# Paired key sums, two value buffers and token loads from ScalarE's queue in a two-layer kernel

## The chip, the cores and the metric

The kernel runs on the 8 cores of one Trainium2 chip. Each core computes one of 8 batch rows, with the same program and its own data. The time of a run is that of its slowest core, in device microseconds (us); runs of one kernel are summed up by their median.

## The reference, cut to what matters

Two layers, each an attention-like mixer and an expert network, on an input of 8 x 512 tokens x 256 channels. The change touches the first layer alone. Its mixer is a recurrence in both directions over the 512 tokens, for 16 heads of 16 keys and 16 values:

```python
def fwd_step(S, inp):
    rt, kt, vt, wt = inp
    S = jnp.exp(wt)[..., None] * S + kt[..., None] * vt[..., None, :]
    return (S, jnp.einsum('bhk,bhkv->bhv', rt, S))
...
y = (y_f + y_b).transpose(1, 0, 2, 3).reshape(B, T, D)
y = y * jax.nn.sigmoid(dx @ gate_w + gate_b)
...
return yn * g @ Wo
```

Here `S` is a 16 x 16 state of each head, and a weight `r` sums it over the keys. Beside it stands an expert network: each token goes to 2 of 8 experts, `silu(x W1) * (x W2)` times `W3`. The second layer has global and windowed attention and 16 experts.

## The kernel before, in words

**The loop.** The first layer's experts and its recurrence run in one loop of `STEPS` = 30 steps, two steps for each of `NJ` = 15 jobs. A job is one expert's 128 token slots: jobs 0 to 7 are the experts, 8 to 14 take what didn't fit, with weights gathered by index. An `up` step makes half of the hidden columns, `turn_hidden` turns them, `down` multiplies them back, and `copy_y` on ScalarE copies a job's output, which SP stores (`store_y`, L373). Weights have three buffers (`NW`); those of jobs 0 to 7 come through SP's queue, those of the later jobs from GpSimd's (`gather_weights`, L490), and a job without tokens moves no weights.

**The recurrence** is cut into `NG` = 16 groups: half `c` of the channels (128 rows, 8 heads x 16 keys) and `VQ` = 2 values each. For a group SP loads the two value rows, repeated over the 16 keys, with eight DMAs (`load_values`, L380). VectorE multiplies keys and values (`outer`, L692), scans forwards and backwards (`scan`, L702, four scans), adds the two (`sum_ways`, L717), weighs with `r` (`weigh`, L721). TensorE sums over the keys with a constant 0/1 matrix, in fp32, and writes 32 rows of bank 7 for each value (`sum_keys`, L1146): a group's two values lie in two of four row blocks of 32 (`rows, at = divmod(q + 8 * j, 4)`), so groups q and q + 4 together fill all four. There are `VR` = 3 buffers of values, two of products and two of sums (`fwd`).

**The order** is written out by hand. VectorE's work on a group is three pieces; four pieces run ahead of the loop and 44 over 28 steps. `SUM_STEPS` says in which step TensorE sums a group: the step after that in which the group is weighed, which is 0, 2, 4, 6, 7, 9, 11 and so on by twos to 27, and 28. Within a step TensorE does `up`, `turn_tokens`, `down`, `turn_hidden`, `sum_keys`. VectorE does the first piece, the product with silu (L689), then the other pieces.

**The queues.** SP goes through the same steps in order and waits at each item: a token tile (L371), then values (L388), up weights (L359), down weights (L364), a store (L375). It loads values for group n when the product of group n - 3 is made (`kv_made`). In step 15 it loads 1.5 MB of the second layer's down weights (L436). Token tiles (128 x 256) have three buffers. ScalarE's stream in a step: silu, `copy_y`, `copy_hidT`, `copy_xgT`. `copy_y` of job j waits until the store of job j - 2 has landed.

**Behind the loop** the half `c` = 1 of the recurrence is gated (`gate_y`), turned, normalized over the heads, turned back, scaled on ScalarE (`scale_back`, L974), multiplied by the gate (`gate_heads`, L762) and by `Wo` (`mixer_out`, L1170). GpSimd gathers the experts' outputs when all are stored (`gather_outputs`, L504), and VectorE adds all to the tokens (`residual`, `combine`). Between these ScalarE and VectorE split the second layer's up weights into two fp16 halves (`high_ffn1`, L966; `low_ffn1`, L821) from two staging buffers that lie in the value buffers.

Of the kernel before, what the change touches and what calls it, by code (L numbers as in the profile page):

```python
# [21 lines left out]
P = 128  # L22
CORES = 8
NB, T, D = 8, 512, 256
C2 = D // P
# [95 lines left out]
def layer_zero(nc, a, v_dram, xg_dram, yg_dram, keep):  # L121
    with ExitStack() as ctx:
# [11 lines left out]
        GROUPS = [(c, q) for c in range(C2) for q in range(K // VQ)]  # L134
        NG = len(GROUPS)
        VR = 3
# [77 lines left out]
        fwd = sb("fwd", [P, 2, VQ, T])  # L214
# [23 lines left out]
        ysel = fwd[:].rearrange("p i j t -> p (i j t)").rearrange("p (k t d) -> p k t d", k=2, d=D)  # L238
# [32 lines left out]
        stage1 = v_rep[:].rearrange("p i j t -> p (i j t)").rearrange("p (s n) -> p s n", s=2)  # L271
        FFN1 = [(a["ffn1_up"][:, n, c], keep["up_h"][:, n, c], keep["up_l"][:, n, c]) for n in range(2) for c in range(C2)]
        assert stage1.shape[2] == MT1 * P
# [53 lines left out]
        def _(sp):  # L327
# [63 lines left out]
            def load_ffn1(i):  # L391
                if i == 0:
                    sp.wait_ge(kv_made, NG)
                if i >= 2:
                    sp.wait_ge(ffn1_l_made, i - 1)
                sp.dma_start(stage1[:, i % 2], FFN1[i][0]).then_inc(stage1_in[i % 2], 16)
# [19 lines left out]
            for s in range(STEPS + 2):  # L416
                j, odd = divmod(s + 7, 2)
                if odd == 0 and 3 < j < NJ:
                    load_tokens(j)
# [24 lines left out]
        def _(pool):  # L444
# [59 lines left out]
            def gather_outputs():  # L504
                pool.wait_ge(y_ps, NG)
# [26 lines left out]
        def _(dve):  # L532
# [169 lines left out]
            def scan(n, some):  # L702
                c, q = GROUPS[n]
                dve.wait_ge(kv_made, n + 1)
                if n >= 2:
                    dve.wait_ge(y_ps, n - 1)
# [4 lines left out]
                for j in some:  # L711
                    dve.tensor_tensor_scan(fwd[:, n % 2, j, :], w[:, c, :], kv[:, n % 2, j, :], 0.0,  # L712
# [4 lines left out]
            def sum_ways(n):  # L717
                dve.wait_ge(scanned, 2 * VQ * (n + 1))
                dve.tensor_tensor(fwd[:, n % 2], fwd[:, n % 2], bwd[:], ALU.add).then_inc(summed, 1)  # L719

            def weigh(n):  # L721
# [4 lines left out]
                dve.tensor_tensor(fwd[:, n % 2], fwd[:, n % 2],  # L726
# [3 lines left out]
            def gate_y(c):  # L730
                dve.wait_ge(y_ps, (c + 1) * (K // VQ))
# [89 lines left out]
            def low_ffn1(i):  # L821
                dve.wait_ge(ffn1_h_made, i + 1)
                dve.tensor_tensor(FFN1[i][2], stage1[:, i % 2], FFN1[i][1], ALU.subtract).then_inc(ffn1_l_made, 1)
# [39 lines left out]
        def _(act):  # L863
# [28 lines left out]
            def copy_xgT(j):  # L892
# [5 lines left out]
                act.activation(xgT[:, j % 2].rearrange("p c n -> p (c n)"), bank[6][:, D:2 * D], ACT.Copy).then_inc(xgT_out, 1)  # L898

# [66 lines left out]
            def high_ffn1(i):  # L966
                act.wait_ge(stage1_in[i % 2], 16 * (i // 2 + 1))
                act.activation(FFN1[i][1], stage1[:, i % 2], ACT.Copy).then_inc(ffn1_h_made, 1)
# [10 lines left out]
            for s in range(STEPS + 2):  # L979
# [9 lines left out]
                if s == 0:  # L989
                    copy_xgT(1)  # L990
# [1128 lines left out]
```

## Time and profile before

| what | us |
|---|---|
| median of 3 runs | 396.54 |
| the 3 runs | 396.54, 396.44, 419.86 |
| the profiled execution, its time | 392.81 |
| its span (slowest core, core 7) | 391.1 |
| spans of the 8 cores | 385.2 to 391.1 |
| TensorE matmul busy on core 7 | 338.8 (87%) |
| VectorE busy | 284.9 (73%) |
| ScalarE busy | 152.5 (39%) |
| GpSimd busy | 69.4 (18%) |

The span runs from a core's first to its last instruction. Times in the rows below are microseconds from the span's start, of one profiled execution, on the core that is named. PE is TensorE, PEld its weight loads, DVE VectorE, ACT ScalarE, POOL GpSimd, SP SyncE; a q behind a name is the engine's queue of issues. A bracket at the end of a row gives the idle time before it and what ended it. The DMA share is the mean busy share of 16 DMA engines.

### The profile page before, as it was taken

Reading aid. Unit: us, or ns where it says so; the run is one execution under the profiler, and the core shown is the slowest. Engines: PE = TensorE matmul, PEld = TensorE weight load, DVE = VectorE, ACT = ScalarE, POOL = GpSimd, SP = SyncE. Lnnn points to the kernel's source line nnn. Section 1 sums busy time; section 2 is a strip of 40 time slices with the busy share of each in tenths; the row PEclk is TensorE's granted clock in tenths of the full one; section 3 lists DMA queues with packets and bytes.
Section 4 is the critical chain, followed back from the end, with each engine's and each line's share of the span. In section 5 each row is a group of like instructions: output and inputs, shape, how many; then the busy total and the mean of one; then the engine's idle time right before and its main releaser. Section 6 shows DMA issues by size and latency. Waiting matters only on the chain. (4 is left out here: it accounts for less than half of the span.)

```text
span 391.1 us, 5488 instructions; the slowest of 8 cores (385.2 to 391.1 us)
## 1 busy us (share of the span) xinstructions
PE 338.8 (87%) x1928; PEld 205.9 (53%) x1928; DVE 284.9 (73%) x453; ACT 152.5 (39%) x303; POOL 69.4 (18%) x75
## 2 busy tenths in 40 slices
PE   0795748999999988999999580899899999998996
PEld 0522213666666656666666360464444447776675
DVE  3899979999788996899994677499974342194112
ACT  1354443222222221222223540553775562547751
POOL 3372650000001220223510054310000000300000
PEclk9999887999999998999999956699999999999999
DMA  6997779899999999992007821000000000000001
GB/s 150 268 263 256 172 153 235 213 259 313 270 303 297 291 312 317 317 280 74 15 14 259 278 62 60 0 2 1 2 0 3 0 2 0 2 0 2 3 2 55
DMA packets 20860, 53.80 MB, mean 138 GB/s; under 512 B 7184, under 2 KB 11952, under 8 KB 19168
## 3 DMA queue, kind: packets, MB, share of 16 engines
q1 hardware_dynamic: 17616, 42.09, 39.2%
q0 software_dynamic: 2784, 11.02, 8.9%
q10 hardware_dynamic: 432, 0.34, 0.3%
q8 instruction: 16, 0.26, 0.3%
q14 instruction: 12, 0.10, 0.1%
HBM read 54.08 MB, written 6.03 MB: 154 GB/s over the span
## 5 line engine op out<-in xcount | busy, mean ns | idle before, releaser
L1101 PE MATMUL b_bank<-b_up_w,b_xgT 128*128 128x384 f32 (+2 forms) x300 | 80.6, 416 | 0.6 <-ACT b_xgT L898 0.6
L1101 PEld LDWEIGHTS b_bank<-b_up_w,b_xgT 128*128 128x128 f32 x300 | 52.6, 191 | 31.7 <-issue 13.5
L1134 PE MATMUL b_bank<-b_down_w,b_work 128*128 128x256 f32 x180 | 48.7, 400 | 1.2 <-ACT b_work L889 1.2
L1685 ACT ACTIVATE b_prob<-b_bank 128x384 f32<-128x384 f32 (+1 forms) x72 | 35.4, 542 | 14.5 <-PE b_bank L1867 14.3
L882 ACT ACTIVATE b_work<-b_bank 128x384 f32<-128x384 f32 (+1 forms) x30 | 13.9, 464 | 66.7 <-PE b_bank L1101 65.0
L712 DVE TENSOR_TENSOR_SCAN b_fwd<-consts,b_kv 128x512 f32<-128x512 f32 x32 | 38.8, 1213 | 0.0
L714 DVE TENSOR_TENSOR_SCAN b_bwd<-b_kv,consts 128x511 f32<-128x511 f32 x32 | 38.3, 1196 | 0.0
L1134 PEld LDWEIGHTS b_bank<-b_down_w,b_work 128*128 128x128 f32 x180 | 31.1, 192 | 10.3 <-issue 5.8
L1764 PE MATMUL b_bank<-b_xh,ffn 128*128 128x512 f16 x96 | 30.4, 379 | 0.0
L1863 PE MATMUL b_bank<-b_qT,b_kz 96*128 96x192 f16 (+4 forms) x128 | 27.3, 273 | 2.2 <-ACT b_prob L1685 2.0
L1019 PE MATMUL b_bank<-b_work 128*128 128x512 f16 x66 | 19.6, 455 | 10.9 <-ACT consts L929 7.5
L889 ACT ACTIVATE b_work<-b_bank 128x384 f32<-128x384 f32 x30 | 14.7, 490 | 25.6 <-PE b_bank L1112 17.6
L1867 PE MATMUL b_bank<-consts 128*128 128x128 bf16 (+1 forms) x128 | 23.9, 230 | 0.0
L689 DVE TENSOR_TENSOR b_work<-b_work,b_bank 128x384 f32<-128x384 f32 (+1 forms) x30 | 15.2, 507 | 11.8 <-ACT b_work L882 11.8
L494 POOL DMA_INDIRECT b_up_w<-in_ffn_up,b_weight_row x7 | 11.2, 1602 | 67.1 <-PE b_bank L1101 65.5
L1817 PE MATMUL b_bank<-ffn,b_hid 128*128 128x256 f32 x96 | 22.7, 382 | 0.0
L699 DVE TENSOR_TENSOR b_kv<-consts,b_v_rep 128x1024 f32<-128x1024 f32 x16 | 21.2, 1324 | 0.0
L1863 PEld LDWEIGHTS b_bank<-b_qT,b_kz 96*128 96x128 f16 x128 | 12.3, 97 | 16.4 <-ACT b_prob L1685 11.1
L1879 PE MATMUL b_bank<-b_prob,b_v 128*32 128x64 f32 (+5 forms) x352 | 20.1, 325 | 0.4 <-ACT b_prob L1685 0.2
L1557 DVE RECIPROCAL b_den<-b_bank 128x16 f32<-128x16 f32 x8 | 2.1, 258 | 24.4 <-PE b_bank L1893 24.4
L499 POOL DMA_INDIRECT b_down_w<-in_ffn_down,b_weight_row x7 | 10.2, 1462 | 53.6 <-PE b_bank L1134 53.6
L719 DVE TENSOR_TENSOR b_fwd<-b_fwd,b_bwd 128x1024 f32<-128x1024 f32 x16 | 19.5, 1220 | 0.2
(256 smaller groups left out, 563.5 us busy)
## 6 DMA issues: line engine op xcount, KB each, us to landing
b_up_w<-in_ffn_up SPq DMA_DIRECT2D x8, 1408.0 KB, 13.8
b_v_rep<-scratch_v SPq DMA_DIRECT2D x128, 64.0 KB
b_down_w<-in_ffn_down SPq DMA_DIRECT2D x8, 768.0 KB, 14.7
b_v_rep<-in_ffn_up SPq DMA_DIRECT2D x4, 768.0 KB, 5.3
b_xg<-scratch_xg SPq DMA_DIRECT2D x15, 128.0 KB
scratch_yg<-b_work SPq DMA_DIRECT2D x15, 128.0 KB
scratch_xg<-b_bwd SPq DMA_DIRECT2D x1, 1536.0 KB, 12.3
ffn<-in_ffn_down SPq DMA_DIRECT2D x1, 1536.0 KB
```

Of the source, the lines that this page charges most:

```text
L699: dve.tensor_tensor(kv[:, n % 2], k[:, c].rearrange("p (o t) -> p o t", o=1).broadcast_to([P, VQ, T]), v_rep[:, n % VR], ALU.mult).then_in ...
L712: dve.tensor_tensor_scan(fwd[:, n % 2, j, :], w[:, c, :], kv[:, n % 2, j, :], 0.0, ALU.mult, ALU.add).then_inc(scanned, 1)
L714: dve.tensor_tensor_scan(bwd[:, j, T - 2::-1], kv[:, n % 2, j, T - 1:0:-1], w[:, c, T - 1:0:-1], 0.0, ALU.add, ALU.mult).then_inc(scanned, 1)
L1019: ins = pe.matmul(ps, ww, vv, start=first and n == 0, stop=last and n == 2)
L1101: ins = pe.matmul(ps[:, to:to + size], xgT[:, j % 2, c], up_w[:, j % NW, c, first:first + size], start=c == 0, stop=c == C2 - 1)
L1134: ins = pe.matmul(bank[6][:, 0:D], hidT[0:size, j % 2, m], down_w[0:size, j % NW, m], start=m == 0, stop=m == HT0 - 1)
L1685: act.activation(prob[i % 2][:, heads[0]:heads[0] + len(heads), 0:width], src, ACT.Exp, scale=0.25).then_inc(s["exp_out"], 1)
L1764: ins = pe.matmul(ps, w, v, start=first and n == 0, stop=last and n == 2)
L1817: ins = pe.matmul(bank[4 + t // 2][:, t % 2 * D:t % 2 * D + D], hid[:, m, cols], down1[:, m], start=n == 0, stop=n == MT1 - 1)
L1863: pe.matmul(ps, kz[0:R6, h, i * P:(i + 1) * P], qT[0:R6, 2 * j + h // 2, start:start + width], start=True, stop=False)
L1867: ins = pe.matmul(ps[:, 0:masked], identb, mask[:, 0:masked], start=False, stop=True)
L1879: ins = pe.matmul(bank[2][32 * h:32 * h + 32, lo:hi], v1[:, i, h], prob[i % 2][:, h, lo - start:hi - start], start=i == 0, stop=hi == T an ...
```

## The change

- Groups are taken in the order 0, 4, 1, 5, 2, 6, 3, 7 of each half, and one call sums two neighbours: four matmuls to four row blocks. There are 8 calls, in the steps of the second group of each pair: 2, 6, 9, 13, 17, 21, 25, 28.
- The sums get three buffers (`FW` = 3), the values two (`VR` = 2). A load of values for group n now waits for the product of group n - 2. Group 2's load moves from before the loop to its first step.
- Token tiles from the fifth on are loaded by ScalarE, right after the copy that frees the buffer; SP no longer loads them.
- The second staging buffer moves to the product buffers, and its first load waits for the last scan.
- Behind the loop the third `high_ffn1` goes behind `scale_back`, so the last `copy_y` and `scale_back` come ahead of it; the third `low_ffn1` goes behind `gate_heads`.

```diff
-        GROUPS = [(c, q) for c in range(C2) for q in range(K // VQ)]
+        GROUPS = [(c, q) for c in range(C2) for m in range(K // VQ // 2) for q in (m, m + K // VQ // 2)]
-        VR = 3
+        VR = 2
+        FW = 3
...
-        stage1 = v_rep[:].rearrange("p i j t -> p (i j t)").rearrange("p (s n) -> p s n", s=2)
+        stage1 = [x.rearrange("p i j t -> p (i j t)")[:, 0:MT1 * P] for x in (v_rep[:], kv[:])]
...
+                if i == 1:
+                    sp.wait_ge(scanned, 2 * VQ * NG)
...
-                j, odd = divmod(s + 7, 2)
-                if odd == 0 and 3 < j < NJ:
-                    load_tokens(j)
...
                 if s == step_of(3 * NG - 4) + 1:
                     load_ffn1(0)
+                if s == step_of(3 * NG - 2) + 1:
                     load_ffn1(1)
...
-                if n >= 2:
-                    dve.wait_ge(y_ps, n - 1)
+                if n >= FW:
+                    dve.wait_ge(y_ps, (n - FW) // 2 + 1)
...
-            low_ffn1(2)
             for c in range(C2):
                 gate_heads(c)
+            low_ffn1(2)
             low_ffn1(3)
...
+            def load_more_tokens(j):
+                if j < NJ:
+                    act.wait_ge(xgT_ps, j - 2)
+                    act.dma_start(xg[:, j % 3], xg_dram[j * P:(j + 1) * P, :]).then_inc(xg_in[j % 3], 16)
...
                 if s == 0:
                     copy_xgT(1)
+                    load_more_tokens(4)
                 if s % 2 and (s + 3) // 2 < NJ:
                     copy_xgT((s + 3) // 2)
+                    load_more_tokens((s + 3) // 2 + 3)
...
-                    high_ffn1(2)
             for c in range(C2):
                 scale_back(c)
+            high_ffn1(2)
             high_ffn1(3)
...
-            def sum_keys(n):
-
-                c, q = GROUPS[n]
-                pe.wait_ge(weighed, n + 1)
-                if q == 0 and c:
-                    pe.wait_ge(y_made, c)
-                for j in range(VQ):
-                    rows, at = divmod(q + j * (K // VQ), 4)
-                    ins = pe.matmul(bank[7][32 * rows:32 * rows + 32], key_sum[:, KEPT - HC * at:KEPT - HC * at + 32],
-                                    fwd[:, n % 2, j], start=at == 0, stop=at == 3)
+            def sum_keys(pair):
+                pe.wait_ge(weighed, 2 * pair + 2)
+                if pair == NG // 4:
+                    pe.wait_ge(y_made, 1)
+                for n in (2 * pair, 2 * pair + 1):
+                    for j in range(VQ):
+                        rows, at = divmod(GROUPS[n][1] + j * (K // VQ), 4)
+                        ins = pe.matmul(bank[7][32 * rows:32 * rows + 32], key_sum[:, KEPT - HC * at:KEPT - HC * at + 32],
+                                        fwd[:, n % FW, j], start=at == 0, stop=at == 3)
                 ins.then_inc(y_ps, 1)
...
-                for n in range(NG - 1):
-                    if s == SUM_STEPS[n]:
-                        sum_keys(n)
+                for pair in range(NG // 2 - 1):
+                    if s == SUM_STEPS[2 * pair + 1]:
+                        sum_keys(pair)
```

## Rows read from the trace of the kernel before

**Rows 1.** Comparison of the cores: span, mean granted TensorE clock.
```profile
core 2: 388.1 us, clock 0.951
...
core 5: 390.4 us, clock 0.951
...
core 7: 391.1 us, clock 0.952
```

**Rows 2.** Busy time by stretch, core 5: PE, PEld, DVE, ACT, POOL, clock, DMA.
```profile
120.00:140.00 20.00, 20.00 (x89) 13.10 (x89) 18.84 (x21) 5.13 (x12) 3.56 (x3) 1.00 1.03 302
140.00:160.00 20.00, 20.00 (x92) 13.09 (x91) 19.02 (x20) 5.64 (x15) 5.96 (x4) 1.00 0.99 300
```

**Rows 3.** Timeline of TensorE, core 7: start, length, line, shapes, records.
```profile
101.98 1.05 PE L1154 MATMUL b_bank<-b_fwd,b_key_sum 128*32 128x512 f32 x4
102.97 2.85 PE L1101 MATMUL b_bank<-b_up_w,b_xgT 128*128 128x384 f32 x8
...
112.93 2.85 PE L1101 MATMUL b_bank<-b_up_w,b_xgT 128*128 128x384 f32 x8
...
281.62 1.06 PE L1879 MATMUL b_bank<-b_prob,b_v 128*32 128x512 f32 x8
282.62 0.34 PE L1863 MATMUL b_bank<-b_qT,b_kz 96*128 96x384 f16 x1
```

**Rows 4.** Waits between 60 and 210 us, core 5, then (last row) core 2.
```profile
DVE b_work L689 <- ACT b_work L882: 7.9, 7, 2.1
...
ACT b_work L904 <- DMA scratch_yg<-b_work: 3.0, 1, 3.0
...
PEld b_bank L1101 <- DMA b_up_w<-in_ffn_up,b_weight_row: 0.8, 1, 0.8
...
DVE b_work L689 <- ACT b_work L882: 5.8, 6, 1.9
```

**Rows 5.** Timelines of VectorE and TensorE, core 5: groups 10 and 12, the end.
```profile
144.78 1.22 DVE L699 TENSOR_TENSOR b_kv<-consts,b_v_rep 128x1024 f32<-128x1024 f32 x1
...
163.53 1.22 DVE L699 TENSOR_TENSOR b_kv<-consts,b_v_rep 128x1024 f32<-128x1024 f32 x1
...
205.19 0.56 DVE L689 TENSOR_TENSOR b_work<-b_work,b_bank 128x384 f32<-128x384 f32 x1 [1.94 <-ACT b_work L882]
...
204.56 1.05 PE L1154 MATMUL b_bank<-b_fwd,b_key_sum 128*32 128x512 f32 x4
```

**Rows 6.** SP's issues, core 5; landing of L436; DMA queues, 160 to 170 us.
```profile
141.49 0.52 SPq L436 DMA_DIRECT2D ffn<-in_ffn_down  x1
...
146.02 3.82 SPq L388 DMA_DIRECT2D b_v_rep<-scratch_v  x8
...
DMA to landing us min/median/max: 18.4/18.4/18.4
...
q0 software_dynamic: 355, 2.59, 81.3%
q1 hardware_dynamic: 377, 0.59, 20.6%
```

**Rows 7.** A token tile on core 7: SP's issue, TensorE's wait; an issue of ScalarE.
```profile
135.00 0.43 SPq L371 DMA_DIRECT2D b_xg<-scratch_xg  x1
...
147.81 0.41 PE L1143 MATMUL b_bank<-ident,b_xg 128*128 128x128 f32 x2 [2.16 <-issue]
...
0.82 0.41 ACTq L864 DMA_DIRECT2D x_tok<-in_x  x1
```

**Rows 8.** Behind the loop, core 5; last row TensorE on core 7.
```profile
221.76 1.48 ACT L968 ACTIVATE ffn<-b_v_rep 128x1536 f16<-128x1536 f32 x1 [2.53 <-DMA b_v_rep<-in_ffn_up]
...
225.78 5.43 PE L1173 MATMUL b_bank<-b_rwkv_wo,b_y 128*128 128x256 f32 x16 [3.22 <-DVE b_y L764]
...
235.64 1.07 DVE L787 SCALAR_TENSOR_TENSOR x_tok<-b_fwd,b_w_sel,x_tok 128x256 f32<-128x256 f32 x2 [0.95 <-DMA b_fwd<-scratch_yg,b_slot_id]
...
228.66 6.24 PE L1173 MATMUL b_bank<-b_rwkv_wo,b_y 128*128 128x256 f32 x16 [1.00 <-DVE b_y L764]
```

More of the change, by code:

```diff
@@ L213, in layer_zero @@
         kv = sb("kv", [P, 2, VQ, T])
-        fwd = sb("fwd", [P, 2, VQ, T])
+        fwd = sb("fwd", [P, FW, VQ, T])
         bwd = sb("bwd", [P, VQ, T])
@@ L236, in layer_zero @@
         y_sq = tw[:].rearrange("p (n d) -> p n d", d=K)
-        ysel = fwd[:].rearrange("p i j t -> p (i j t)").rearrange("p (k t d) -> p k t d", k=2, d=D)
+        ysel = fwd[:, 0:2].rearrange("p i j t -> p (i j t)").rearrange("p (k t d) -> p k t d", k=2, d=D)
         def pair_of(high, low, c):
@@ L393, in load_ffn1 @@
                     sp.wait_ge(kv_made, NG)
+                if i == 1:
+                    sp.wait_ge(scanned, 2 * VQ * NG)
                 if i >= 2:
                     sp.wait_ge(ffn1_l_made, i - 1)
-                sp.dma_start(stage1[:, i % 2], FFN1[i][0]).then_inc(stage1_in[i % 2], 16)
+                sp.dma_start(stage1[i % 2], FFN1[i][0]).then_inc(stage1_in[i % 2], 16)
             def load_consts1():
@@ L504, in gather_outputs @@
             def gather_outputs():
-                pool.wait_ge(y_ps, NG)
+                pool.wait_ge(y_ps, NG // 2)
                 for n in range(2):
@@ L711, in scan @@
                 for j in some:
-                    dve.tensor_tensor_scan(fwd[:, n % 2, j, :], w[:, c, :], kv[:, n % 2, j, :], 0.0,
+                    dve.tensor_tensor_scan(fwd[:, n % FW, j, :], w[:, c, :], kv[:, n % 2, j, :], 0.0,
                                            ALU.mult, ALU.add).then_inc(scanned, 1)
@@ L718, in sum_ways @@
                 dve.wait_ge(scanned, 2 * VQ * (n + 1))
-                dve.tensor_tensor(fwd[:, n % 2], fwd[:, n % 2], bwd[:], ALU.add).then_inc(summed, 1)
+                dve.tensor_tensor(fwd[:, n % FW], fwd[:, n % FW], bwd[:], ALU.add).then_inc(summed, 1)
             def weigh(n):
@@ L725, in weigh @@
                 dve.wait_ge(unit_out, unit_end["r"] - 1 + c)
-                dve.tensor_tensor(fwd[:, n % 2], fwd[:, n % 2],
+                dve.tensor_tensor(fwd[:, n % FW], fwd[:, n % FW],
                                   r[:, c].rearrange("p (o t) -> p o t", o=1).broadcast_to([P, VQ, T]), ALU.mult)\
@@ L730, in gate_y @@
             def gate_y(c):
-                dve.wait_ge(y_ps, (c + 1) * (K // VQ))
+                dve.wait_ge(y_ps, (c + 1) * (K // VQ) // 2)
                 dve.scalar_tensor_tensor(y[:, c], gate[:, c], 1.0, bank[7][:], ALU.add, ALU.mult).then_inc(y_made, 1)
@@ L822, in low_ffn1 @@
                 dve.wait_ge(ffn1_h_made, i + 1)
-                dve.tensor_tensor(FFN1[i][2], stage1[:, i % 2], FFN1[i][1], ALU.subtract).then_inc(ffn1_l_made, 1)
+                dve.tensor_tensor(FFN1[i][2], stage1[i % 2], FFN1[i][1], ALU.subtract).then_inc(ffn1_l_made, 1)
             for q in range(AHEAD):
@@ L967, in high_ffn1 @@
                 act.wait_ge(stage1_in[i % 2], 16 * (i // 2 + 1))
-                act.activation(FFN1[i][1], stage1[:, i % 2], ACT.Copy).then_inc(ffn1_h_made, 1)
+                act.activation(FFN1[i][1], stage1[i % 2], ACT.Copy).then_inc(ffn1_h_made, 1)
             def copy_y_half(c, tiles, ps):
@@ L1197, in _ @@
                 if s == SCAN_STEPS:
-                    sum_keys(NG - 1)
+                    sum_keys(NG // 2 - 1)
                 if s == SCAN_STEPS + 1:
```

1 line of the change is left out of this document (removed).

## The prediction

> **What bounds the kernel now.** I read the comparison of the cores first. The time is that of the slowest core, and two cores end almost together: core 7 at 391.1 us and core 5 at 390.4, with core 2 at 388.1 [rows 1]. Whatever helps core 7 alone is worth 0.7 us. The profiled execution took 392.81 us, 1.7 more than its span of 391.1. The median of the runs shown is 396.54, 3.7 above the profiled one. I work on the spans and add the difference to 396.5.
>
> The change sits in the loop of 30 steps of the first layer (about 64 to 217 us of the span) and in the stage behind it (to 244 us). The busy times by stretch, on core 5, show TensorE at 20.00 of 20 us in the loop, VectorE at 18.84 and 19.02 (from 120 to 160 us), and the 16 DMA engines at a share of 1.03 and 0.99 [rows 2]. So three things are full at once, and the question is which one is left when TensorE gets lighter. The timelines and waits of core 5 answer it.
>
> **Part 1, key sums in four blocks.** Before, one group's call issues two matmuls to two row blocks. The next work starts 0.99 us after it (101.98 to 102.97) [rows 3]. The attention of the second layer issues the form that the change will use: four matmuls of the same tile, 128x32 weights and 512 columns, into four row blocks (eight records, where the sums had four). It takes 1.00 us (281.62 to 282.62) [rows 3]. So four blocks cost what two cost. Sixteen calls of 0.99 become eight of 1.00: 15.8 - 8.0 = 7.8 us of TensorE's work goes. Bounds: 0 (if nothing overlaps; the count of instructions is the same, so no loss) and 7.9 (if a pair costs just the 0.99 of a group). I take 7.8, as the rows are of the same shape. A job of two steps, 9.96 us now (102.97 to 112.93), would take about 9.5.
>
> The call comes one group later for the first group of each pair. Its sum buffer stays occupied longer, hence three of them. VectorE's scan of group n now waits for the pair that held its buffer; by the step numbers that pair's call stands a step or more ahead of the scan in every case (closest: pair 1 at the end of step 6, the scan of group 5 in step 7). Cost 0; if that cover were gone, the price would be one call, 1.0 us.
>
> What VectorE allows: on core 5 it waited 7.9 us for silu results between 60 and 210 us [rows 4], 1.94 of them after the last group [rows 5]. So its work can end 6.0 us sooner at most. The last call follows the last weighing at once (now it comes at 204.56, 1.31 after 203.25) [rows 5], which adds 1.2. Ceiling from VectorE: 7.2 us on core 5.
>
> **Part 2, value buffers cut from three to two.** This is the price. The load for group n is issued when the product of group n-2 has been formed, no longer n-3. Look at core 5: the product of group 10 ends at 146.0 (144.78 + 1.22). SP then issues eight value loads at 146.02, which before were for group 13, and after are for group 12 [rows 5, 6]. On the same queue, just ahead, lies the 1.5 MB load of the second layer's weights (141.49), which lands 18.4 us after its issue, at 159.9 [rows 6]. Behind it come a token tile and the values, 0.13 + 0.52 = 0.65 MB. Between 160 and 170 us SP's queue moved 0.59 MB while the gathered weights of the other queue took 81.3% of the engines [rows 6]. At that rate the values land at 159.9 + 11.0 = 170.9. Were the queue alone, at the 302 GB/s of the loop [rows 2], it would be 162.1. I take 168, nearer to the row of that very stretch. Group 12's product starts at 163.53 now [rows 5], so it would start 4.5 us later than now. VectorE then has 203.25 - 163.53 - 0.4 = 39.3 us of work to the last weighing, and ends at 207.3. The call comes at 207.4 against 204.56: **2.8 us later**. With the 162.1 there is no delay from it, and with 170.9 it is 5.7 us.
>
> Do earlier requests bring earlier landings? All of them are made by TensorE's and VectorE's progress, which could be 4 us ahead there. But the engines' share is already full, so the same bytes end at the same time, and what comes sooner for one queue comes later for another. Two rows agree. TensorE's weight load already waited 0.8 us for a gathered matrix on core 5, and ScalarE's copy of an expert output waited 3.0 us for the store two jobs back [rows 4]. A faster TensorE meets both waits sooner and gains little from them. Early groups are covered worse than now by one group, about 9 us; group 2's values are asked for after the first token tile is turned. I give that 0 to 2 us, hidden by the later waits of VectorE.
>
> **Part 3, token tiles from ScalarE's queue.** On core 7 a tile issued at 135.00 on SP held TensorE until 147.81, with 2.16 us of idle time [rows 7]. From ScalarE the eleven loads leave as soon as the buffer is free, 5 steps ahead where it was 3. Issue costs 0.41 us on that engine [rows 7], 11 times 0.41 = 4.5 us, in the pauses in which it waits for TensorE's up matmuls, so 0 on the path; in the open it would be at most 4.5. Core 7 gains the stall back, core 5 has none. What is late next on core 7 is group 12's values again: its loop gains only some 1 to 2 us, and I put it at 389.2. SP loses the loads; the weights, value loads and stores that stood behind them there go out up to 0.5 us sooner.
>
> The token tile took 12.8 us on SP's queue [rows 7], far more than its 128 KB need at 302 GB/s. That is the backlog ahead of it. The Trainium skill, "DMA: Bandwidth & Descriptors", section "Issuing engines are not separate DMA queues", holds that spreading transfers over several issuers saves only the time of issuing, as the same engines serve all. By that rule the stall on core 7 stays. The sum is the same with it, as group 12's values are later than the stall; but in rival 1 core 7 would end at 383.3 in place of 381.1, behind core 2, for 388.7 in place of 388.4, and its chance to pass 2% falls from a half to a third. No run so far shows which holds.
>
> **Part 4, the stage behind the loop.** On core 5 ScalarE waited 2.53 us for a staged load, ran the 1.48 us copy, and only then copied the last output and scaled the normalized heads. TensorE's output product stood 3.22 us idle [rows 8]. With the copy moved behind, that idle time falls to about the 1.00 of core 7 [rows 8]: 2.2 gained. The product itself ran 5.43 us on core 5 and 6.24 on core 7, so I give 0.8 back. The last output is copied 4.0 us sooner (2.53 + 1.48), so the gathers start sooner and the 0.95 us wait of the sums [rows 8] goes. The two staged copies then run behind, beside TensorE's product, 0. The first staged load lies in a value buffer as before; the second now lies in a product buffer and waits for the last scan, which has ended when SP comes to it: 0. Sum on core 5: 2.2 - 0.8 + 0.95 = 2.4 gained. Bounds 0 to 4.
>
> **The sum.** Core 5: 390.4 + 2.8 - 2.4 = 390.8. Core 7: 389.2. The slowest core goes from 391.1 to 390.8, that is 0.3 less: 396.5 - 0.3 = **396.2 us**. The ends of part 2 (2.9 less, 2.9 more) and of part 4 (2.4 worse, 1.6 better) give 391.5 to 401.5 for this case.
>
> **Rivals.**
> 1. The transfers give way, and VectorE is the bound. For: TensorE's 7.8 us are real, and the share is the time that packets took, not bytes, and may have room left in it. Against: the 0.8 us wait on gathered weights. Core 5: 390.4 - 7.2 - 2.4 = 380.8. Core 7: 391.1 - 7.8 - 2.2 = 381.1. Core 2 has only 5.8 us of such waits [rows 4], of which I take 1.9 to lie behind the last group, as on core 5: 388.1 - 3.9 - 1.2 = 383.0, then the slowest. 391.1 - 383.0 = 8.1, and 396.5 - 8.1 = 388.4, 2.0% less.
> 2. Half way: group 12's values land by about 163, and TensorE is held only by the gathered weights. The loop gains some 1.5 to 2 us on core 5 and the stage behind it 2.4: 392.5.
> 3. Slower: a value load takes longer than the two groups that it now has. The point is 17.5 us (146.0 to 163.5); above it every pair of groups waits for the load. The load issued at 146.02 would take 22 us with my 168. If that held for the five groups from 9 to 13, each group would lose (22 - 17.5) / 2 = 2.3 us, 11.3 in all, less 2.4 behind the loop: 396.5 + 8.9 = 405.4. For: the share is full from 120 to 160 us [rows 2]. Against: only the loads behind the 1.5 MB one are known to be so slow.
> 4. The four blocks don't overlap here, because the weights change between records: TensorE keeps its work, the values still hold group 12, and only part 4 gains: 396.
>
> **How the numbers follow.** The forecast 0.46, rival 1 0.14, rival 2 0.29, rival 3 0.06, rival 4 0.05. A difference of 2% (7.9 us) is about what a measurement of this kernel can tell from no change. Faster by over 2%: 0.10 (rival 1's better half and the tail of rival 2). Slower: 0.05 (most of rival 3). Within: 0.85. The range from 388.0 to 401.5 leaves out rival 3 and a good part of rival 1.
>
> **What would show it.** Part 1: eight calls of eight records, about 1.0 us each. Part 2: VectorE's product of group 12 waits for value loads for several microseconds on core 5, at 160 to 170 us. TensorE shows gaps in 150 to 205 us, where it has none now. Part 3: no wait on token tiles. Part 4: the copy of the last output comes right behind the square root, and the gathers some 3 us sooner after it on core 5. It is wrong if VectorE never waits for values and the last call comes at 200 us or sooner on core 5.

## The result and the profile after

The changed kernel is slower: 404.96 us, median of 6 runs (403.61 to 430.14), against 395.59 for the kernel before (6 runs, 391.07 to 419.86). The ratio is 1.0231, with a 95% interval of 1.0165 to 1.0298. So it is slower beyond the noise; whether by more than 2 per cent the interval leaves open. The profiled execution took 403.79 us. In some executions the cores of one die ran longer at a lower clock, and the ratios leave these out: that of the change rests on two of its six runs, 403.79 and 403.61 us.

First the cores. The last one is now core 3, which was among the first before (385.4 us), and the spread has grown from 6 to 16 us.

```profile
core 0: 386.2 us, clock 0.951
...
core 3: 402.1 us, clock 0.941
...
core 5: 395.2 us, clock 0.940
...
core 7: 399.7 us, clock 0.935
```

Next the busy time by stretch, in the order TensorE, its weight loads, VectorE, ScalarE, GpSimd, clock, DMA share, GB/s: core 5, which [rows 2] showed, and then core 3.

```profile
120.00:140.00 20.00, 20.00 (x98) 13.95 (x97) 19.67 (x21) 5.03 (x12) 4.55 (x4) 1.00 1.01 305
140.00:160.00 20.00, 16.72 (x75) 10.86 (x74) 12.66 (x13) 3.91 (x11) 3.89 (x4) 0.91 1.00 304
160.00:180.00 20.00, 15.38 (x53) 8.84 (x52) 13.51 (x17) 3.78 (x10) 3.78 (x3) 0.76 0.73 185
```

```profile
160.00:180.00 20.00, 11.44 (x54) 8.13 (x52) 8.68 (x9) 3.07 (x8) 4.50 (x4) 0.87 0.93 308
180.00:200.00 20.00, 17.64 (x75) 11.16 (x76) 19.86 (x24) 4.70 (x11) 3.61 (x2) 0.87 0.27 83
```

From 140 us on, VectorE is no longer full (12.66 of 20 us on core 5, 19.02 before), and TensorE isn't either, while the DMA engines are as full as before up to 160 us (1.00, 0.99 before). On core 3 that lasts until 180 us. Then the DMA share drops to 0.27 and VectorE is full again. The compute engines wait for transfers. Which ones, the waits between 60 and 225 us say: first core 5 (60 to 210 us, to be laid beside [rows 4]), then core 3.

```profile
DVE b_kv L699 <- DMA b_v_rep<-scratch_v: 14.5, 4, 6.3
ACT b_work L909 <- DMA scratch_yg<-b_work: 12.6, 4, 4.9
```

```profile
ACT b_work L909 <- DMA scratch_yg<-b_work: 23.0, 4, 11.2
DVE b_kv L699 <- DMA b_v_rep<-scratch_v: 20.7, 5, 11.3
```

VectorE's product (L699) waits for value loads: 14.5 us on core 5 and 20.7 on core 3, where the kernel before had no such wait. ScalarE's copy of an output waits for stores for 12.6 and 23.0 us, against 3.0 on core 5 before. The timelines place these waits. Here is core 5: VectorE's products of groups 8, 10, 11 and 12, and among them SP's issues of the loads for groups 10, 11 and 12 and of the 1.5 MB load (L436).

```profile
121.78 1.23 DVE L699 TENSOR_TENSOR b_kv<-consts,b_v_rep 128x1024 f32<-128x1024 f32 x1
...
123.03 4.59 SPq L388 DMA_DIRECT2D b_v_rep<-scratch_v  x8
...
131.44 3.79 SPq L388 DMA_DIRECT2D b_v_rep<-scratch_v  x8
...
136.47 0.46 SPq L436 DMA_DIRECT2D ffn<-in_ffn_down  x1
...
142.55 1.23 DVE L699 TENSOR_TENSOR b_kv<-consts,b_v_rep 128x1024 f32<-128x1024 f32 x1 [2.81 <-DMA b_v_rep<-scratch_v]
...
143.80 4.07 SPq L388 DMA_DIRECT2D b_v_rep<-scratch_v  x8
...
156.26 1.22 DVE L699 TENSOR_TENSOR b_kv<-consts,b_v_rep 128x1024 f32<-128x1024 f32 x1 [4.75 <-DMA b_v_rep<-scratch_v]
...
171.53 1.23 DVE L699 TENSOR_TENSOR b_kv<-consts,b_v_rep 128x1024 f32<-128x1024 f32 x1 [6.32 <-DMA b_v_rep<-scratch_v]
```

And core 3, from the product of group 8 to that of group 13:

```profile
124.14 1.22 DVE L699 TENSOR_TENSOR b_kv<-consts,b_v_rep 128x1024 f32<-128x1024 f32 x1
...
125.39 4.60 SPq L388 DMA_DIRECT2D b_v_rep<-scratch_v  x8
...
134.85 3.54 SPq L388 DMA_DIRECT2D b_v_rep<-scratch_v  x8
...
142.08 0.69 SPq L436 DMA_DIRECT2D ffn<-in_ffn_down  x1
...
147.82 1.23 DVE L699 TENSOR_TENSOR b_kv<-consts,b_v_rep 128x1024 f32<-128x1024 f32 x1 [4.66 <-DMA b_v_rep<-scratch_v]
...
149.07 4.75 SPq L388 DMA_DIRECT2D b_v_rep<-scratch_v  x8
...
158.76 1.22 DVE L699 TENSOR_TENSOR b_kv<-consts,b_v_rep 128x1024 f32<-128x1024 f32 x1 [1.98 <-DMA b_v_rep<-scratch_v]
...
179.00 1.23 DVE L699 TENSOR_TENSOR b_kv<-consts,b_v_rep 128x1024 f32<-128x1024 f32 x1 [11.28 <-DMA b_v_rep<-scratch_v]
...
190.71 1.22 DVE L699 TENSOR_TENSOR b_kv<-consts,b_v_rep 128x1024 f32<-128x1024 f32 x1
```

The view of line 436 gives the time from its issue to its landing, first on core 5, then on core 3:

```profile
DMA to landing us min/median/max: 31.5/31.5/31.5
```

```profile
DMA to landing us min/median/max: 29.7/29.7/29.7
```

Since each of these products began when its values had landed, the time from the first issue to the product is the time of the load:

| load of group | core 5: issued, product, time | core 3: issued, product, time |
|---|---|---|
| 10 | 123.03, 142.55, 19.5 | 125.39, 147.82, 22.4 |
| 11 | 131.44, 156.26, 24.8 | 134.85, 158.76, 23.9 |
| 12 | 143.80, 171.53, 27.7 | 149.07, 179.00, 29.9 |

With two buffers a load has the time of two groups, about 17.5 us. All six took longer. Core 3 made the product of group 12 at 160.46 before and at 179.00 now, 18.5 us later, and its span grew by 16.7. Here are the products of groups 8, 12 and 13 in the kernel before.

```profile
123.83 1.22 DVE L699 TENSOR_TENSOR b_kv<-consts,b_v_rep 128x1024 f32<-128x1024 f32 x1
...
160.46 1.22 DVE L699 TENSOR_TENSOR b_kv<-consts,b_v_rep 128x1024 f32<-128x1024 f32 x1
...
172.17 1.22 DVE L699 TENSOR_TENSOR b_kv<-consts,b_v_rep 128x1024 f32<-128x1024 f32 x1
```

The granted TensorE clock of core 3 fell in this stretch, where TensorE stood idle (0.87 from 160 to 200 us), but that added nothing to the delay: from group 12 to group 13 VectorE took 11.7 us in both kernels (179.00 to 190.71, 160.46 to 172.17).

The rows that answer to [rows 3] and [rows 8] are those of core 5: the last call, the last copy of an output, its store, the output product, the first gather.

```profile
210.82 1.06 PE L1160 MATMUL b_bank<-b_fwd,b_key_sum 128*32 128x512 f32 x8 [1.84 <-DVE b_fwd L726]
211.82 1.56 PE L1141 MATMUL b_bank<-b_down_w,b_work 128*128 128x256 f32 x6
...
225.42 0.36 ACT L909 ACTIVATE b_work<-b_bank 128x256 f32<-128x256 f32 x1
...
225.81 0.33 SPq L375 DMA_DIRECT2D scratch_yg<-b_work  x1
...
229.67 6.42 PE L1179 MATMUL b_bank<-b_rwkv_wo,b_y 128*128 128x256 f32 x16 [0.83 <-DVE b_y L764]
...
231.16 2.50 POOL L510 DMA_INDIRECT b_fwd<-scratch_yg,b_slot_id  x1 [32.21 <-DMA scratch_yg<-b_work]
```

A call of eight records takes 1.00 us (210.82 to 211.82), as forecast. The output product waits 0.83 us, 3.22 before. The copy comes 14.6 us after the last call, against 18.6 before (223.15 - 204.56), so 4.0 sooner. But the gathers begin 5.7 us after the copy, against 2.8 before (225.99 - 223.15).

### The profile page after: what moved, and what is told of

It reads as the page before. It is cut to its first block and busy times, and to the rows that moved or that the text cites. A ratio compares the mean times of both kernels' runs of the same rounds, so it can differ in the third digit from the quotient of the medians.

```text
span 402.1 us, 5488 instructions; the slowest of 8 cores (386.2 to 402.1 us)
## 1 busy us (share of the span) xinstructions
PE 333.1 (83%) x1928; PEld 205.2 (51%) x1928; DVE 283.9 (71%) x453; ACT 152.5 (38%) x303; POOL 68.4 (17%) x75
## 5 line engine op out<-in xcount | busy, mean ns | idle before, releaser
L1691 ACT ACTIVATE b_prob<-b_bank 128x384 f32<-128x384 f32 (+1 forms) x72 | 35.4, 541 | 14.5 <-PE b_bank L1873 14.3
L1141 PEld LDWEIGHTS b_bank<-b_down_w,b_work 128*128 128x128 f32 x180 | 31.4, 194 | 10.4 <-issue 5.8
L699 DVE TENSOR_TENSOR b_kv<-consts,b_v_rep 128x1024 f32<-128x1024 f32 x16 | 21.2, 1326 | 20.7 <-DMA b_v_rep<-scratch_v 20.7
L1119 PE MATMUL b_bank<-ident,b_work 128*128 128x128 f32 x90 | 16.4, 294 | 15.6 <-DVE b_work L689 15.6
L889 ACT ACTIVATE b_work<-b_bank 128x384 f32<-128x384 f32 x30 | 14.7, 490 | 31.1 <-PE b_bank L1119 26.6
L1026 PE MATMUL b_bank<-b_work 128*128 128x512 f16 x66 | 18.7, 437 | 9.0 <-ACT consts L934 5.7
L1873 PE MATMUL b_bank<-consts 128*128 128x128 bf16 (+1 forms) x128 | 23.9, 230 | 0.0
L1119 PEld LDWEIGHTS b_bank<-ident,b_work 128*128 128x128 f32 x90 | 10.3, 141 | 23.0 <-DVE b_work L689 17.8
L499 POOL DMA_INDIRECT b_down_w<-in_ffn_down,b_weight_row x7 | 10.2, 1463 | 65.7 <-PE b_bank L1141 65.7
L494 POOL DMA_INDIRECT b_up_w<-in_ffn_up,b_weight_row x7 | 9.6, 1375 | 65.0 <-PE b_bank L1108 63.4
L1869 PEld LDWEIGHTS b_bank<-b_qT,b_kz 96*128 96x128 f16 x128 | 12.3, 97 | 16.4 <-ACT b_prob L1691 11.1
L719 DVE TENSOR_TENSOR b_fwd<-b_fwd,b_bwd 128x1024 f32<-128x1024 f32 x16 | 19.5, 1221 | 0.2
## 6 DMA issues: line engine op xcount, KB each, us to landing
ffn<-in_ffn_down SPq DMA_DIRECT2D x1, 1536.0 KB, 29.7
```

What stands on the lines that cost most here:

```text
L699: dve.tensor_tensor(kv[:, n % 2], k[:, c].rearrange("p (o t) -> p o t", o=1).broadcast_to([P, VQ, T]), v_rep[:, n % VR], ALU.mult).then_in ...
L1119: ins = pe.transpose(bank[4 + half][0:size, m * P:(m + 1) * P], prod[:, half, m * P:m * P + size], ident[:])
L1141: ins = pe.matmul(bank[6][:, 0:D], hidT[0:size, j % 2, m], down_w[0:size, j % NW, m], start=m == 0, stop=m == HT0 - 1)
L1691: act.activation(prob[i % 2][:, heads[0]:heads[0] + len(heads), 0:width], src, ACT.Exp, scale=0.25).then_inc(s["exp_out"], 1)
L1869: pe.matmul(ps, kz[0:R6, h, i * P:(i + 1) * P], qT[0:R6, 2 * j + h // 2, start:start + width], start=True, stop=False)
L1873: ins = pe.matmul(ps[:, 0:masked], identb, mask[:, 0:masked], start=False, stop=True)
```

## The experiments

Four theories were tried. Q: the third value buffer is the price. T: the token tiles on a second queue are. S: the paired calls hold up VectorE or TensorE. P: the paired calls do free TensorE, and late transfers take that back (V is its rival: they free nothing that counts). Most runs put one part back, or ease the transfers, and so each names what it starts from. Ratios are to the kernel before, measured beside each. Waits are those between 60 and 210 us.

**e1: the change, with three value buffers.**

```diff
-        VR = 2
+        VR = 3
```

> The changed kernel with three value buffers again (VR = 3), all else as changed. Theory Q (the loss is the third buffer: with two, a group's values are asked for one group later and wait behind the full DMA queues): on core 3 VectorE's product (20.7 us of waits on value loads in the changed kernel) waits under 2 us in all after 60 us, the store waits of ScalarE (23.0 us there) fall to under 8, and the time is 386 to 393 us, at or below the kernel before. Theory T (token tiles on a second queue take the engines' time from the values): the waits stay above 10 us and the time above 400. Theory S (the paired calls hold VectorE's scans or TensorE): the same, above 400, with waits of the scans on the calls.

Measured: 1.0019 (0.9969 to 1.0070). Nearly the whole loss is gone with this one number, as Q says; T and S fall as main causes of it. The waits on values went on six cores; cores 3 and 5 kept 4.9 and 2.5 us. Two of Q's numbers missed: the time is not below the kernel before, and ScalarE's waits for stores stayed at 12.8 to 20.9 us a core. Cores 1 and 2 ended at 381.2 us; cores 3 and 4, whose waits follow, at 393.7 and 392.4.

```profile
ACT b_work L909 <- DMA scratch_yg<-b_work: 17.2, 3, 7.4
DVE b_kv L699 <- DMA b_v_rep<-scratch_v: 4.9, 1, 4.9
```

```profile
ACT b_work L909 <- DMA scratch_yg<-b_work: 14.7, 2, 8.5
DVE b_work L689 <- ACT b_work L882: 9.7, 4, 4.4
PE b_bank L1150 <- ACT b_xgT L898: 7.6, 2, 5.6
```

The second set (core 4) shows how a late store spreads: ScalarE stands at the copy, the tokens' copy and silu behind it come late, and TensorE and VectorE wait for those.

**e2: the kernel before, with two value buffers alone.**

```diff
-        VR = 3
+        VR = 2
-        stage1 = v_rep[:].rearrange("p i j t -> p (i j t)").rearrange("p (s n) -> p s n", s=2)
+        stage1 = [x.rearrange("p i j t -> p (i j t)")[:, 0:MT1 * P] for x in (v_rep[:], kv[:])]
```

> The kernel before with two value buffers alone (the second staging buffer moves to the product buffers, as in the change). Theory Q: slower than before by 7 to 15 us, 402 to 410, with VectorE's product waiting 10 us or more on value loads on cores 3 and 7, most of it for group 12. Theories T and S: as before, 392 to 398.

Measured: 398.53 us, 1.0113 (1.0016 to 1.0210). The waits came where Q puts them, 10.2 us on core 3 and, in the row below, 12.5 on core 7. The price is smaller than Q's range: about half of what the buffer costs with the paired calls (1.0231 against 1.0019).

```profile
DVE b_kv L701 <- DMA b_v_rep<-scratch_v: 12.5, 3, 9.9
```

**e3: the change, with the 1.5 MB load in step 24.**

```diff
-                if s == 15:
+                if s == 24:
                     sp.dma_start(keep["down1"], a["ffn1_down"]).then_inc(consts1_in, 16)
```

> The changed kernel with the 1.5 MB load of the second layer's down weights in step 24 in place of step 15, behind the last value load on SP's queue. Theory Q: the values of groups 12 and 13 no longer lie behind it; the wait for group 12 on core 3 falls from 11.3 us to under 4, the sum of such waits there from 20.7 to under 9, and the time to 391 to 398. If the gathered weights alone make the values late, the waits stay above 15 us and the time above 401. Theory T: above 401 as well.

Measured: 397.00 us, 1.0073 (1.0039 to 1.0108), in Q's range of times. On core 3 the waits on values fell from 20.7 to 7.3 us, the longest from 11.3 to 3.5. On the other cores 8.1 to 12.8 us remained, so the 1.5 MB load is most of the loss on the slowest core but not the only thing ahead of the values.

**e4: the change, with token tiles back on SP.**

```diff
             for s in range(STEPS + 2):
+                j, odd = divmod(s + 7, 2)
+                if odd == 0 and 3 < j < NJ:
+                    load_tokens(j)
...
-                    load_more_tokens(4)
...
-                    load_more_tokens((s + 3) // 2 + 3)
```

> The changed kernel with the token tiles back on SP's queue. Theory Q: the values stay late, the time is 401 to 411 (token tiles now wait in the same queue too, so up to some us more). Theory T: the values come in time and the time is 392 to 397. Theory S: 403 to 406, as the changed kernel.

Measured: 400.46 us, 1.0161 (1.0085 to 1.0236), its interval across that of the change, the time half a microsecond under Q's range. The values stay late (17.7 us on core 3, 18.1 on core 6), which is Q. The store waits did fall, to 0 to 8.9 us a core, but TensorE now stood at token tiles on every core (10.8 us on core 3). So moving the tokens changes which wait appears, and little of the time hangs on it.

**e5 and e6: three value buffers and tokens on SP; then the late load too.** The edits are those of e1, e4 and e3.

> The changed kernel with three value buffers and the token tiles back on SP's queue: what is left of the change is the paired calls and the stage behind the loop. Theory Q+T (two prices, one for the third buffer, one for the token tiles on a second queue, both paid as lateness on SP's queue): ScalarE's waits for stores, 12.8 to 20.9 us on each core with three buffers and tokens from ScalarE, fall under 6, and the time is 1 to 2 per cent below the kernel before. Theory Q alone: store waits as before this edit, time within 1 per cent of the kernel before.

> The same, with the 1.5 MB load of down weights in step 24 in place of step 15. If the DMA engines' backlog is what binds the slowest cores: all cores end within 384 of their span, no wait on values or stores over 3 us, and the time is 2 per cent or more below the kernel before. If VectorE binds with three buffers anyway: as the run without this edit, within 0.5 per cent.

Measured: e5 1.0056 (1.0021 to 1.0091), e6 391.49 us, 0.9945 (0.9912 to 0.9979). The hoped-for 1 to 2 per cent of e5 didn't come. The store waits did shrink, to 1.6 to 7.4 us on cores 0 to 3, but there TensorE stood at token tiles for 2.3 to 5.0 us, so one wait was traded for another, as in e4. e6 misses both forecasts: it is better than e5 by 1.1 per cent and no 2 per cent below the kernel before. Its core 0 had no wait on any transfer and ended at 378.2 us; the other seven waited 5.9 to 13.8 us for stores, five of them 3.2 to 4.0 us for token tiles too, and ended at 382.5 to 389.4.

**e7 and e8: the kernel before, with token tiles from ScalarE alone, and with the late load alone.**

> The kernel before with the token tiles from ScalarE's queue alone. Theory T: ScalarE's waits for stores rise from 0 to 5.6 us a core to over 8 on most cores, and the time rises by 0.5 to 1.5 per cent. Without T: the token waits on cores 3 and 7 (2.4 and 2.2 us) go, and the time is the same or up to 0.5 per cent less.

> The kernel before with the 1.5 MB load in step 24 alone. If the backlog of the DMA engines costs the kernel before anything: the waits on token tiles (cores 3, 7), stores (3.0 to 5.6 us on cores 3, 5, 6, 7) and gathered weights (0.8) go, core 7 ends some 4 us sooner, and the time is 0.5 to 1 per cent less. If it was all hidden: the same.

Measured: e7 0.9995 (0.9953 to 1.0037), e8 391.44 us, 0.9953 (0.9919 to 0.9988). T falls: the waits for stores are at most 5.4 us, and the move of the tokens costs and gains nothing that can be told, though the waits on token tiles (2.4 us on core 3, 2.2 on core 7) went. The late load alone takes away every wait on a transfer in the loop, and is worth half a per cent.

**e9 and e10: four output buffers, with the paired calls (on e6) and without them (on e8).**

```diff
-        ysb = carve(4 * GATE + 2 * HT0 * P, 2 * D, "p (i n) -> p i n", i=2)
+        YB = 4
+        ysb = carve(4 * GATE + 2 * HT0 * P, YB * D, "p (i n) -> p i n", i=YB)
...
-                if j >= 2:
-                    act.wait_ge(y_stored[j % 2], 16 * (j // 2))
+                if j >= YB:
+                    act.wait_ge(y_stored[j % YB], 16 * (j // YB))
```

> Three value buffers, token tiles on SP's queue, the 1.5 MB load in step 24 (the run of 0.9945), and four output buffers in place of two, so that the copy of an output waits for the store four jobs back. Theory P (the paired calls do free 7.8 us of TensorE, and ScalarE's wait for stores, 5.9 to 13.8 us on seven cores there, takes it back): no wait for stores over 1 us, all cores near the 378.2 of the one core that had no such wait, the time 2 to 3 per cent below the kernel before. Theory V (the paired calls free nothing, VectorE or the DMA engines bind anyway): within 0.5 per cent of 0.9945.

> The kernel before with the 1.5 MB load in step 24 and four output buffers. It had no waits for stores left with the load alone, so the time is as there, 0.993 to 0.998. Theory P: the last run is 2 per cent or more faster than this one, which is what the paired calls and the stage behind the loop are worth. Theory V: the two are the same.

Measured: e9 391.14 us, 0.9928 (0.9882 to 0.9973); e10 391.97 us, 0.9956 (0.9923 to 0.9990). e9 has the lowest ratio of the kernels that compute the whole result, ahead of both that the case began with, but not by P's 2 per cent, and not measurably ahead of e10. In the time, then, V's forecast came out. The store waits went. TensorE stood at token tiles (L1152) on all cores, 2.8 to 8.0 us, the longest on core 6. The profile names no releaser for it, but the instruction is the one that turns the loaded tile.

```profile
PE b_bank L1152 <- issue: 8.0, 2, 7.1
```

**e11: the change, with four output buffers alone** (the edit of e9).

> The changed kernel with four output buffers alone. If the values are the price (theory Q), VectorE's waits on value loads stay at 8 to 20 us a core and the time above 1.015, though ScalarE's waits for stores (8.5 to 23.0 us) go. If the store waits were the price: at or below 1.005.

Measured: 401.12 us, 1.0183 (1.0113 to 1.0253). The store waits went, the waits on values stayed (15.1 us on core 3, in the row below, 17.8 on core 6), and so did the loss. The stores were a companion, not the cause of the loss.

```profile
DVE b_kv L700 <- DMA b_v_rep<-scratch_v: 15.1, 4, 8.6
```

**e12: the kernel before, with the new order behind the loop alone.**

```diff
-            low_ffn1(2)
             for c in range(C2):
                 gate_heads(c)
+            low_ffn1(2)
...
-                    high_ffn1(2)
             for c in range(C2):
                 scale_back(c)
+            high_ffn1(2)
```

> The kernel before with the order behind the loop alone (the third staged copy behind the scaling, the third low half behind the gates). By the prediction's part 4: core 5's idle 3.2 us ahead of the output product falls to about 1, and the time is 0.3 to 0.6 per cent less. If the gathers set the end of that stage, which begin when the last store has landed behind the second layer's constants on SP's queue: no gain, 0.998 to 1.002.

Measured: 0.9974 (0.9927 to 1.0022): between the two forecasts, and no gain that can be told from none. Core 5's wait ahead of the output product fell to 0.83 us there too.

**e13, e14 and e15: the late load and four output buffers, with the whole change but three value buffers; with the whole change; and with the kernel before and its tokens on ScalarE.**

> The whole change (token tiles from ScalarE too), with three value buffers, the 1.5 MB load in step 24 and four output buffers. The run without the token move kept waits of TensorE on token tiles, 2.8 to 8.0 us a core. Theory P: these go, no wait on a transfer over 1 us is left on most cores, the cores end near 378 to 384 and the time is 1.5 to 3 per cent below the kernel before. Theory V: 0.990 to 0.996, as the runs with the late load.

> The same with the two value buffers of the change. Theory Q: VectorE waits 5 to 12 us a core on value loads, and the time is 1 to 2 per cent above the run with three, at 0.998 to 1.008. If two buffers are enough once the 1.5 MB load and the stores are out of the way: the same as with three.

> The kernel before with the same three edits of transfers (token tiles from ScalarE, the 1.5 MB load in step 24, four output buffers), without the paired calls and the stage behind the loop. Both theories: 0.993 to 0.998, bound by TensorE's 9.96 us a job and VectorE. Its distance to the run with the paired calls and three value buffers is what these are worth when no transfer is late: 1.5 to 2.5 per cent by theory P, under 0.5 by theory V.

Measured: e13 391.26 and 391.75 us, two runs and so no interval, where the kernel before had 392.9; e14 400.52 us, 1.0147 (1.0077 to 1.0216); e15 392.42 us, 0.9967 (0.9929 to 1.0006). e14 settles Q: even with the 1.5 MB load and the stores out of the way, two buffers leave VectorE 7.6 to 14.5 us of waits on values on every core, and cost nearly 2 per cent against e13. That is more than Q's range of 0.998 to 1.008. e13's time is close to V's forecast again, 0.4 per cent below the kernel before and level with e15. What P says shows only core by core. Here are five cores of e13.

```profile
core 0: 389.4 us, clock 0.947
core 1: 380.3 us, clock 0.946
core 2: 380.6 us, clock 0.955
...
core 6: 377.8 us, clock 0.959
core 7: 388.3 us, clock 0.942
```

Cores 1, 2 and 6 had no wait on a transfer between 60 and 210 us, and end at 377.8 to 380.6. In e8, where no core had one but the calls were the old ones, the cores ended at 383.3 to 389.1, with a median of 387.3; in e15, with e13's transfers and the old calls, cores 1, 2 and 6 ended at 390.1, 387.1 and 387.0. So in these executions the paired calls and the stage behind the loop are worth 6 to 10 us to a core whose transfers are in time. Averaged over all cores of two runs of e13 and ten of e15, the gain is smaller, 3.2 us (384.6, 387.8), and for the slowest core of each run it is 0.6 us (389.7, 390.3). Core 7 of e13 still waited 5.2 us for values, and core 0 stood 8.6 us at its down products, in two pauses for which the profile names no releaser. The time is that of these cores.

```profile
PE b_bank L1142 <- issue: 8.6, 2, 6.8
```

```profile
DVE b_kv L700 <- DMA b_v_rep<-scratch_v: 5.2, 2, 4.1
```

**e16, e17 and e18: half the bytes of each later value load, in the kernel before, in the change, and in the change with three buffers.**

```diff
-                    sp.dma_start(v_rep[h * K:(h + 1) * K, n % VR],
-                                 src[h].rearrange("(o j) t -> o j t", o=1).broadcast_to([K, VQ, T]))...
+                    some = VQ if n < VR else VQ // 2
+                    sp.dma_start(v_rep[h * K:(h + 1) * K, n % VR, 0:some],
+                                 src[h][0:some].rearrange("(o j) t -> o j t", o=1).broadcast_to([K, some, T]))...
```

These three kernels leave out one of the two value rows of each later group, so their result is not that of the reference; they serve for their times alone.

> The kernel before with every value load from the fourth group on moving one of its two value rows (the other row of the buffer keeps what an earlier group left, so the recurrence is computed on old values there; all else, instructions and waits, is the same): 3.4 MB less of some 31 to 35 that a core moves from 60 to 180 us. The waits on transfers go; bound by TensorE's job: 0.985 to 0.997.

> The changed kernel with the same (3.7 MB less). If what made two value buffers slow is the DMA engines' backlog, the value loads now land in time: VectorE's waits on them fall from 8.5 to 20.7 us a core to under 4, and the time is 0.97 to 0.985, clearly below the kernel before with half values, as the paired calls are then worth their 7 us. If two buffers are too few whatever the load (the time of one load as such): waits above 6 us a core, at or above 1.0.

> The changed kernel with three value buffers and half value loads (3.4 MB less). By the backlog: no waits on transfers over 2 us, 0.97 to 0.98, the same as with two buffers within 0.5 per cent. Theory V: 0.985 to 0.997 as the kernel before with half values.

Measured: e16 0.9914 (0.9876 to 0.9953), e17 1.0031 (1.0004 to 1.0058), e18 0.9885 (0.9828 to 0.9942). The forecast that fewer bytes would bring the values of e17 in time missed: two buffers still leave 2.5 to 16.0 us of waits on values, and cost 1.5 per cent against three. e18's time is V's. The rows below are core 3 of e17: first the products of groups 11 and 12, then the stretches from 140 us. With about a tenth fewer bytes (32.76 MB for 36.28 in the change, on core 3 from 60 to 205 us) the DMA engines are still full from 140 to 160 us, when the gathered weights and the 1.5 MB load come, and the load of group 12 still comes 10.2 us late. So what two buffers lack is the distance to bridge that stretch; this much less traffic doesn't replace it. In e18 the waits on values are at most 1.8 us, but store waits of 2.6 to 18.6 us remain.

```profile
155.06 1.23 DVE L700 TENSOR_TENSOR b_kv<-consts,b_v_rep 128x1024 f32<-128x1024 f32 x1 [2.75 <-DMA b_v_rep<-scratch_v]
174.23 1.23 DVE L700 TENSOR_TENSOR b_kv<-consts,b_v_rep 128x1024 f32<-128x1024 f32 x1 [10.21 <-DMA b_v_rep<-scratch_v]
```

```profile
140.00:160.00 20.00, 16.96 (x85) 11.74 (x83) 15.65 (x16) 5.71 (x16) 4.77 (x5) 0.97 1.00 283
160.00:180.00 20.00, 14.24 (x49) 8.30 (x50) 9.72 (x12) 2.57 (x6) 1.98 (x2) 0.76 0.88 285
```

## Why the prediction was wrong

The forecast was 396.2 us, in a range of 388.0 to 401.5; it became 404.96. Rival 3, which I gave a chance of 0.06, named 405.4 and the point from which it decides: a value load that takes longer than 17.5 us.

**Part 1, the calls.** The cost was right: eight records take 1.00 us. So was the start: on core 5 VectorE was 5.1 us ahead at group 8 (121.78, against 126.90 for the product of group 8 before). The gain then ran into late transfers, as the forecast had it. Core 3 had no such lead (124.14, 123.83 before): its product of group 2 waited 1.85 us for values and came 3.2 us later than before (71.78, 68.55). I had put such early waits at 0 to 2 us, hidden by later ones; on this core they weren't hidden, and the late start used up the gain.

**Part 2, the value buffers: the step that failed.** The mechanism was the one named, and its size was wrong in three ways.

- *The landing of the 1.5 MB load.* I took 159.9 on core 5, as before. It was issued 5.0 us sooner (136.47, 141.49 in [rows 6]), and took 31.5 us in place of 18.4, so it landed at 168.0. The values of group 12 followed 3.6 us behind (171.53), not 8. I had written that earlier requests don't bring earlier landings, and then kept the old landing for a load whose neighbours, the gathered weights, are asked for earlier too. Over all cores whose landing the profile gives, this load took 12.3 to 24.6 us with the old calls (median 16.4; the kernel before, e2, e7, e12 and e16) and 10.4 to 31.8 with the paired ones (median 25.4; the change, e1, e4, e5, e11, e17 and e18). Earlier requests fit core 5. They don't explain core 3: there the gathered weights of that stretch were asked for 0.1 to 1.2 us later than before (138.21 and 149.45, against 138.14 and 148.21), the load was issued 2.9 us later, and it still took 29.7 us in place of 17.2. So the step that failed is known, and why the load takes longer beside the paired calls stays open.
- *One group.* Groups 10 and 11 were late too: 2.81 and 4.75 us on core 5, beside the 6.32 of group 12. My reason against rival 3, that only loads behind the 1.5 MB one are slow, fell with them: the load of group 10 was issued before that load, and took 19.5 us. e3 shows the same: without the 1.5 MB load in that stretch 8.1 to 12.8 us of waits are left on seven cores.
- *One core.* I priced core 5 and core 7, as they ended last before. The last call on core 5 came 6.3 us later than before, where I had 2.8, and the core ended 4.8 us later, where I had 0.4. Core 3 was never priced, as it had 5.7 us to spare; it lost 16.7.

**What I left out: the stores.** ScalarE's waits for stores rose from at most 5.6 us to between 8.5 and 23.0 us a core. They lie on the same queue. e11 shows that the time hardly hangs on them while the values are late (1.0183, against 1.0231); in e1 and e6 they are the longest waits on transfers that are left.

**Part 3, the token tiles.** The waits on tiles on cores 3 and 7 went, and the time stayed (e7, 0.9995), so the forecast that it decides little held. Tiles from ScalarE landed 5.4 to 14.7 us after their issue on core 7, 10.6 in the median, where one on SP's queue had taken 12.8 [rows 7], and they were asked for two steps sooner; which of the two ended the waits was not tried. The Trainium skill, "DMA: Bandwidth & Descriptors", section "Issuing engines are not separate DMA queues", states that starting DMAs from several engines saves only the time of starting them. By that alone the stall on core 7 would have stayed, and it went, as the forecast had it; the time of e7 (0.9995) agrees with the rule, as nothing was gained.

**Part 4, the stage behind the loop.** Each step came, the product's wait (0.83) and the copy 4.0 us sooner, but not the sum of 2.4. From the last call to the start of the last sum core 5 took 33.5 us before (204.56 to 238.05) and 33.8 after (210.82 to 244.57). The store was issued at 225.81 and the first gather began at 231.16; between them lies the landing of a store that now stands closer behind the second layer's constants and staged weights on SP's queue (issued 3.6 us after the last of them, 7.7 before). That cause is argued from the rows; e12 gives the size: 0.3 per cent, or none.

**Rival 3** came true in its condition: all six loads in the table exceed 17.5 us. Its sum agreed partly by luck. I had five groups on core 5 losing 2.3 us each; it was four groups on core 3, which waited 0.97, 4.66, 1.98 and 11.28 us.

**Rival 1** was right for single cores only, and with the transfers eased: without late ones they ended at 377.8 to 380.6 us (three cores of e13, one of e6), a little below its 380.8 to 383.0. Eight cores with different data don't all get there.

What stays open, beside the long landing, is why two buffers seem to cost twice as much with the paired calls as without them (2.1 per cent from e1 to the change, 1.1 in e2), why the cores differ so much from one another and from run to run, and what a kernel with less traffic between 140 and 180 us would make of the paired calls: no run here had all eight cores free of late transfers and the paired calls at once.

## What to carry to other kernels

A buffer is a distance in time. Before one is taken away, compare the time of each of its loads with the distance that is left, for every load, in the stretch where the queues are fullest, and on every core, the ones with time to spare too. Where an engine gets lighter and the DMA engines are full beside it, a landing time from the old trace is not a bound for the new one: the median of one 1.5 MB load went from 16.4 to 25.4 us here. And the cheap edit may lie elsewhere: moving one 1.5 MB load by nine steps, out of the full stretch, was worth half a per cent by itself, and no kernel with the paired calls that computes the whole result was measurably better.

## What was not expected of the hardware

- The same 1.5 MB load, in the same step of the program, took 18.4 us on core 5 before and 31.5 after, while the DMA share from 140 to 160 us was 0.99 there before and 1.00 after. A full share doesn't say how long one transfer waits.
- As one wait was removed, another was left on the slowest cores: values (20.7 us on core 3), then stores (17.2, in e1), then token tiles (up to 8.0, in e9), then the down products (8.6, on core 0 of e13). For the last two the profile names no releaser.
- About a tenth fewer bytes (e17) left the DMA share at 1.00 from 140 to 160 us on core 3, where the change had 1.01, though the rate there was lower, 283 GB/s against 295. The share tells how long the engines were busy, not how much they moved.
